# Selection matrices of two graph layers by three per-partition scalar comparisons instead of one broadcast comparison

### What is the reference?

```python
# layers A and B (_gin_conv), on x and then on h
agg = jax.ops.segment_sum(x[src], dst, num_segments=N)
h = x + agg
h = jax.nn.relu(h @ W1 + b1)
return h @ W2 + b2
# around them
h = jax.nn.relu(_gin_conv(x, ...W1a...)); h = jax.nn.relu(_gin_conv(h, ...W1b...))
x = _layernorm(x + h)
# layer C
gate_logits = e[src] @ Ws + bs + (e[dst] @ Wd + bd) + (a @ Wa + ba)
msg = jax.nn.sigmoid(gate_logits) * (e[src] @ Wm + bm)
agg = jax.ops.segment_sum(msg, dst, num_segments=e.shape[0])
h = jax.nn.silu(jnp.concatenate([e, agg], axis=-1) @ W1 + b1)
x = _layernorm(_layernorm(e + h @ W2 + b2) ...)
```

### What does the change do?

In layers A and B (`no` 0 and 1) `build` makes the three spans of `sel` one after another. Each is a tensor_scalar comparison of the constant node numbers (4 x 43 or 4 x 42 of them) with one value for each partition, the edge's destination, and is written with a row stride of 129. The instruction before compared all 516 elements with a broadcast second tensor. Column 128 of `sel`, which no product reads, is no longer written. Layer C keeps the one instruction, since the branch returns only for A and B.

```diff
                 if group is None or L["any"]:
                     return
                 r, u = group
+                if L["no"] < 2:
+                    for k, (p0, p1) in enumerate(SPANS):
+                        goes_to = dst_local[:, bass.ds(number(r, u) * K + k, 1)]
+                        last = v.tensor_scalar(sel[u % 2][:, :, p0:p1], local_node[:, 0, :, 0:p1 - p0], goes_to, None, ALU.is_equal)
+                    last.then_inc(L["built"], 1)
+                    return
                 into = sel[u % 2][:].rearrange("p j (k q) -> p k j q", k=K)
                 goes_to = dst_local[:, bass.ds(number(r, u) * K, K)].rearrange("p (k j q) -> p k j q", j=1, q=1).to_broadcast([P, K, J, STEP])
                 v.tensor_tensor(into, local_node, goes_to, ALU.is_equal).then_inc(L["built"], 1)
```

### What did one profiled run look like?

The page is one execution under the profiler, slowest core; times in us unless marked ns, Lnnn a source line. Parts: engine busy times, 40 slices in busy tenths (PEclk is TensorE's granted clock), DMA queues, the critical chain, the costliest instruction groups (busy, mean ns, idle before and its releaser), DMA issues.

```text
span 1508.2 us, 30633 instructions
## 1 busy us (share of the span) xinstructions
PE 1291.7 (86%) x7473; PEld 998.1 (66%) x7473; DVE 1130.6 (75%) x3810; ACT 812.9 (54%) x1668; POOL 988.9 (66%) x1006
## 2 busy tenths in 40 slices
PE   1598888888868988888898289999999999999983
PEld 1476776677757766766676157777777777777762
DVE  5355555555537888888898329999999999999997
ACT  0133333333325666766676346677777777767754
POOL 4677777777757777777776477776666666666300
PEclk9999999999989999999999699999999999999997
DMA  5466666666547777877775356666666666666531
GB/s 75 133 191 192 186 191 189 187 189 191 166 158 249 250 252 235 250 244 244 252 246 185 118 178 201 208 211 202 201 200 199 201 203 204 203 199 206 175 121 68
DMA packets 203376, 292.44 MB, mean 194 GB/s; under 512 B 47248, under 2 KB 86998, under 8 KB 203328
## 3 DMA queue, kind: packets, MB, share of 16 engines
q1 hardware_dynamic: 158784, 226.20, 45.2%
q0 software_dynamic: 31936, 65.52, 16.7%
q10 hardware_dynamic: 12608, 0.20, 0.6%
HBM read 201.91 MB, written 89.87 MB: 193 GB/s over the span
## 4 chain that ended last, share of the span: by engine, by line
PE 46%; DMA 14%; POOL 13%; issue 13%; DVE 9%; ACT 2%; DVEq 1%; POOLq 0%; ACTq 0%; SPq 0%
POOL xsrc L1000 11%; DMA xsrc<-in_x,index 9%; PE bank L826 6%; PE bank L815 5%; PE bank L763 5%; PE bank L801 5%; DMA xsrc<-h,index 5%; PE bank L839 4%; PE bank L860 3%; PE bank L795 3%; PE bank L846 3%; PE bank L851 3%; PE bank L848 3%; PE bank L850 3%; PE bank L766 2%
## 5 line engine op out<-in xcount | busy, mean ns | idle before, releaser
L898 ACT ACTIVATE outt<-ysum,off,rstd 128x128 f32<-128x128 f32 x784 | 321.9, 486 | 95.5 <-DVE off L511 93.7
L1000 POOL DMA_INDIRECT xsrc<-h,index x294 | 300.1, 1021 | 102.0 <-issue 77.7
L1000 POOL DMA_INDIRECT xsrc<-in_x,index x294 | 284.8, 969 | 101.3 <-issue 68.9
L763 PE MATMUL bank<-sel,xsrc 128*128 128x172 f32 (+1 forms) x1176 | 223.1, 325 | 119.2 <-DMA xsrc<-in_x,index 62.0
L1000 POOL DMA_INDIRECT esrc<-x,index x196 | 187.6, 957 | 148.1 <-DVE index L463 70.8
L763 PEld LDWEIGHTS bank<-sel,xsrc 128*128 128x128 f32 x1176 | 179.8, 193 | 146.8 <-issue 116.0
L1000 POOL DMA_INDIRECT edst<-x,index x196 | 197.8, 1009 | 59.7 <-issue 58.8
L476 DVE BATCH_NORM_STATS2 stats<-ysum 128x6 f32<-128x256 f32 x588 | 218.5, 420 | 3.4
L912 ACT ACTIVATE hid<-bank,col_b1a 128x512 f32<-128x512 f32 x98 | 67.4, 688 | 265.1 <-PE bank L771 265.1
L580 DVE COPY hT<-bank 128x512 f32<-128x512 f32 x98 | 67.8, 692 | 189.1 <-PE bank L766 189.1
L472 DVE TENSOR_TENSOR sel<-consts,dst_local 128x516 f32<-128x516 f32 x294 | 202.3, 689 | 0.0
(11 more groups left out here) (131 smaller groups left out, 2383.9 us busy)
## 6 DMA issues: line engine op xcount, KB each, us to landing
xin<-in_x SPq DMA_DIRECT2D x98, 256.0 KB, 3.4
h<-outt SPq DMA_DIRECT2D x98, 256.0 KB, 2.2
xin<-h SPq DMA_DIRECT2D x98, 256.0 KB, 2.9
xres<-in_x SPq DMA_DIRECT2D x98, 256.0 KB, 3.3
x<-outt SPq DMA_DIRECT2D x98, 256.0 KB
xin<-x SPq DMA_DIRECT2D x98, 256.0 KB, 3.4
out_dram<-outt SPq DMA_DIRECT2D x98, 256.0 KB
xsrc<-msgs SPq DMA_DIRECT2D x294, 64.0 KB
```

Of the source, the lines that this page charges most:

```text
L763: te.matmul(acc[:, :, p0:p1], xsrc[u % SLOTS][:, k, :], sel[u % 2][:, :, p0:p1], start=(k == 0), stop=False)
L898: last = a.activation(outt[u % SLOTS][:, j, :], value[:, j, :], ACT.Identity, bias=ln["off"][:, c:c + 1], scale=ln["rstd"][:, c:c + 1])
L1000: g.indirect_dma_start(dest, None, rows, bass.IndirectOffsetOnAxis(ap=index, axis=0)).then_inc(done, 16)
```

### How long did it take before?

| | before |
|---|---|
| time, median of 3 runs (lowest to highest) | 1511.15 us (1509.76 to 1511.31) |
| the profiled execution: its time, its span | 1510.04 us, 1508.2 us |
| busy share of the span: PE, DVE, ACT, POOL | 86%, 75%, 54%, 66% |
| in layer A, 60 to 420 us (360 us): DVE, POOL busy | 185.34 us, 273.47 us (283 instructions) |
| in layer B, 520 to 860 us (340 us): DVE, POOL busy | 275.16 us, 243.02 us (237 instructions) |
| in layer C, 920 to 1460 us (540 us): DVE, POOL busy | 514.63 us, 329.37 us |
| granted TensorE clock in these three stretches | 1.00, 0.95, 1.00 |

### What did the forecast say?

The prediction took GpSimd's gathers to pace layers A and B, with DVE's time also counting in B. It added +2 to +8 us for DVE and about +2 us for the gathers, so 1517 us, range 1503 to 1534.

### Faster or slower?

Faster: a run takes 0.78% less time than it did.

The kernel takes 1499.82 us (median of 4 runs, 1498.5 to 1500.91) against 1511.23 us before on the same chip: a ratio of 0.9922, 95% interval 0.9905 to 0.9939. The profiled execution has a span of 1496.4 us, 11.8 us less than before.

A forecast was written before the change was run, and what follows sets the result against it.

The forecast's parts named there:

- What paces the layers: Layers A and B: GpSimd's gathers set the pace, at least 3.7 us a group; in B a group takes 4.3 us.
- DVE's time: Comparison in three pieces: 0.05 to 0.24 us more per group, hidden in A, 2 to 8 us more in B.
- What DVE does to the gathers: Layers A and B: short comparisons admit gathers sooner but meet them at more points; -5 to +10 us, centre +2.
- the other side: Gathers in A and B: held up less, half the excess, about 15 us, goes, giving 1496 us; faster had chance 0.25.

### Why was the prediction wrong?

**The main cause of the gain.** GpSimd's gathers set the pace of layers A and B, and a gather that began while DVE ran the long two-tensor comparison was held up until that had ended, by up to 0.52 us. In three pieces it is held only for the rest of one: the gathers of B that began under the comparison took 0.22 us over the undisturbed 0.94 us in the mean before, and 0.035 us with the change. The mean gather fell from 1021 to 985 ns in B and from 969 to 958 ns in A. Over 294 gathers each that is 10.6 and 3.2 us, and those are the amounts by which the two stages became shorter; 2 us come back after them, and the profiled span is 11.8 us less. Of the 10.6 us in B about 7.4 come from the comparison; the other 3 are gathers that met the unchanged addition of beta less often, which the prediction did not have. That the length of one instruction does it, more than its kind, was shown both ways: three tensor_tensor comparisons gave the gain as well (1497.7 us, 0.989 of before), with gathers that ended 0.82 us after the single piece they began under, and one tensor_scalar as long as the change's three together made the kernel slower than before (1529 us, 1.009).

**What paces the layers: right, but not followed through in B.** The gathers do. The prediction gave 4.3 us to a group in B, more than its gathers need, and so left room for DVE. That came from a stretch that ran to 860 us, while B's last gather began at 820.5 us. From first to last gather a group of B took 388.5 / 98 = 3.96 us, three gathers of 1.02 us with 0.30 us before each, so the gathers fill it and DVE's own time can add nothing. With the change DVE was busier in B (253 of 280 us, before 239), and B was still shorter.

**DVE's time: right in size, wrong in effect.** Forecast were 0.31 us for a piece, and 0.05 to 0.24 us more for each group after overlaps. The 0.31 us came from splitting one row, 0.42 us for 384 columns, into half the time per column and 0.22 us fixed, which that row alone can't show; a piece took 0.32 us. In A, DVE's next operation began 0.67 us after the first comparison with the change and 0.60 us before (medians), so +0.07 us. The 2 to 8 us that the sum had for this in B are a term that should have been nothing: B's saving equals that of its gathers to 0.1 us. In the trace before, DVE had sat idle for 24 of 280 us in B until TensorE's sum was ready, and only 13 us with the change: most of the added time came out of that.

A tensor_scalar of 1032 columns took 756 ns, a tensor_tensor of 516 took 687 ns, so the former goes through columns about twice as fast. The Trainium skill, "VectorE: DVE Perf Modes", section "The perf-mode tier table", gives fp32 tensor_scalar from SBUF the 2x mode and fp32 tensor_tensor 1x; the trace agrees.

**What DVE does to the gathers: the step that failed.** The prediction saw that one gather under the old comparison took 1.12 us and that the excess in the two layers was 9 and 24 us, and then put the effect of the change at -5 to +10 us, centre +2; it was -13.8 us. This term of the sum is the main error. It argued that short, fast operations, though they let a gather in sooner, would hold it up at more points. That second point exists: under the one long tensor_scalar, gathers that had begun up to 0.47 us ahead of it were lengthened too, to 0.12 us past its end. But a hold lasts only as long as one instruction. At less than half the length (0.32 against 0.76 us), the gathers that had begun ahead of the first of the three comparisons stayed at 0.94 us. Where they met in a gather's late part, DVE did the waiting (a comparison took up to 544 ns, the shortest 289 ns). The prediction weighed the points of contact and not the length of each. It also called the better outcome, "half of the excess, about 15 us, goes", the other side, at 1496 us, when that was close to what came.

The Trainium skill, "SBUF — State Buffer", section "SBUF: two separate sides", says that DVE and GpSimd share a pair of SBUF ports as an exclusive lock that an instruction holds to its end, taken by a DVE operation in a two-port mode, or by one with two SBUF inputs against a GpSimd operation that reads SBUF. The traces agree on which instructions hold the gathers: the two-tensor comparison, the addition of beta and the long tensor_scalar did, operations with one input in PSUM did not. The Trainium skill, same page, section "A bandwidth-pool intuition that's wrong (but worth ruling out)", has a GpSimd DMA that overlaps a DVE copy blocked until about 115 ns after the DVE operation's end; here a gather that had begun ahead of the long tensor_scalar ended 0.12 us after it. The traces differ from the exclusive lock on GpSimd's side: a gather does not keep DVE off for its whole length, since an index copy that began 0.45 us into a gather ran its usual 0.16 us, and only one that began at 0.64 us lasted until the gather's end.

**What is not settled.** In A, three tensor_tensor pieces left the mean gather at 969 ns, as before, so A's 3.2 us needed the tensor_scalar pieces, for a reason that is not shown. And one long operation's loss can't simply be subtracted: with the addition of beta alone in pieces, the excess under it halved, from 10.9 to 5.5 us in 280 us, but that under the still long comparison rose from 6.9 to 9.9 us, and the kernel gained only 0.3% (ratio 0.9972). With both in pieces it took 1497.3 us (0.9894), which can't be told from the change alone. There B's gathers took 4.5 us less again, with DVE busy for 96% of the stretch, but 3.8 us were lost ahead of B's first gather and after its last; why is not shown.

### What carries over to other kernels?

First see whether an engine runs back to back: here the layer's length was 294 times a gather's mean duration plus 0.30 us, so only the gathers' duration could change it, and DVE's busy share said nothing. When GpSimd's indirect DMAs set the pace, compare their mean duration with the shortest one (here 1021 ns with 940 ns): the excess is here what DVE does to them, and matching the long ones against DVE's timeline tells which instruction it is. Cut the long DVE instructions with two SBUF inputs, and the long fast ones, into pieces, even at some cost in DVE time, as long as DVE has idle time to pay with; judge a hold by the length of one instruction, not by the sum. Expect less than the sum of the excesses, since a gather that passes one long instruction may run into the next.

### What did the runs show of the hardware that was not expected?

A gather meets DVE at two points, and which of them counts depends on the kind of DVE instruction. Under a two-input instruction that began more than 0.04 us ahead of it, a gather ends 0.82 us after that instruction's end, or after its own 0.94 us if that is later; one that began ahead of the instruction is not touched. Under the tensor_scalar of 1032 columns (0.76 us) the first holds as well, and a gather that had begun up to 0.47 us ahead also waits, to 0.12 us past the end; from about 0.48 us on, the gather goes first and DVE waits for it. Cutting does not always let a gather in: with beta in four pieces the longest single excess under them was 0.51 us, though the mean was 0.085 us.
